# A six-stage transformer on one core: the first stage loads its own input, and TensorE gets filling products around the stage borders

## The chip, the cores and the metric

One core of a Trainium2 chip runs the whole program. The metric is the device time of one launch in microseconds; lower is better. The core's engines are TensorE (PE for products, PEld for its weight loads), VectorE (DVE), ScalarE (ACT), GpSimd (POOL) and SyncE (SP), which here issues nearly all transfers.

## The reference

`x` is 32 batches of 64 rows of 256 numbers, 2048 rows in all, in float32. Six blocks follow one another, each with a residual. `_layernorm` is the usual one, without weights.

```python
x = x + _L0_xattn_ref(_layernorm(x), ctx_1024, ctx_1024, mask, Wq, bq, Wk, bk, Wv, bv, Wo, bo)  # 16 heads, 256 keys
x = x + _L0_attn_ref(_layernorm(x), Wq, Wk, Wv, Wb, conv_q_w, conv_k_w, conv_v_w, rms_w, Wo)    # delta rule, chunks of 64
x = x + _L0_ffn_ref(_layernorm(x), sim_matrix, gates, q_proj, k_proj, v_proj, o_proj)           # 16 attention experts
x = x + _L1_xattn_ref(_layernorm(x), ctx_1024, ctx_1024, Wq, bq, Wk, bk, Wv, bv, Wo, bo)        # no mask
x = x + _L1_attn_ref(_layernorm(x))                                                             # self attention, no weights
x = x + _L1_ffn_ref(_layernorm(x), gate_w, w1, w2)                                              # top 2 of 8 experts
```

## The kernel before, in words

The residual `res.x` stays in SBUF as 16 tiles of 128 rows. The program is a row of stages: `load_residual`, `cross_attention` ("x0"), `delta_rule`, `delta_output` ("dout"), `switch_attention`, `cross_attention` again ("x1"), `self_and_route`, `moe_experts`. Each stage is a `Stage` with one `nc.Block()`: every engine has its own instruction stream in it, the streams meet only at semaphores, and at the end of the block every engine drains, the stage's semaphores are cleared and all engines meet at a barrier. So a stage starts when its slowest engine has finished the last one.

`load_residual` loads `x` in two halves (SP), then the identity `res.ident` and the 11 transfers of the first cross-attention's weights (`CrossWeights.load`), all counted by one semaphore. DVE fills `res.ones` and takes `bn_stats` of the 16 tiles.

Every stage with a layer norm starts in the same way: DVE turns the 16 statistics into mean and variance (`bn_aggr`), adds epsilon, ACT takes the square root, DVE the reciprocal (`norm_scales_vector`, `norm_scales_scalar`), and only then `normalise` writes the first tile `xn`, which PE transposes.

In `cross_attention` the order of the steps on each engine is written out by hand in `CROSS_ORDERS`; `in_order` walks it, and "K0.2" in it is step K, part 0, of the tile two ahead. The first steps of a tile are x (transpose), Q, K0, K1 (keys, from `ctxT`, which SP loads tile by tile), W0, S0 (scores), W1. ACT copies Q and K out of PSUM, DVE copies W (`x_values`), and all of x, Q, K, W share one PSUM bank, `stage_ps`, so each waits for the copy of the one before. With a mask, DVE first makes `unmask` from the transferred mask (`keep`), ahead of the first `normalise`. Then every engine waits for all 11 weight transfers.

`delta_rule` starts with turn 0, project 0, turn 1, project 1, sums 0, gram 0, turn_v 0, turn 2, project 2. Turn of a tile waits until DVE has done the six pieces of the convolution (`delta_pre`) of the tile before, since both use `qk_ps`.

`self_and_route` runs self attention over pairs of tiles, then a chain of small DVE steps picks two experts a row, counts them (products with `before` and `ones`) and inverts the placement: 32 products of `in_place` with `tagged` on PE, released by DVE in four groups of eight. `moe_experts` gathers rows, multiplies by `w1` and `w2`.

## Time and profile before

| what | value |
|---|---|
| device time, 3 runs | median 1855.49 us (1854.89 to 1859.39) |
| the profiled execution | 1851.46 us, its span 1849.6 us |
| mean granted TensorE clock | 0.954 of full speed |
| PE busy | 1701.4 us, 92% of the span |
| PEld busy | 1274.9 us, 69% |
| DVE, ACT, POOL busy | 968.9, 626.0, 347.1 us |

The span runs from the first to the last instruction; the profiled execution's own time is 1.9 us longer. A granted clock of 1.00 is TensorE's upper level (2.4 GHz), 0.50 its lower one (1.2 GHz). The profile puts the stages at about 0 to 12.8 us (load), to 336.5 (x0), to 602.1 (delta), to 636.5 (dout), to 1131.2 (switch), to 1462.6 (x1), to 1538.8 (self and route), and to the end (experts).

### The profile page before, as it was taken

How to read it: one execution, taken by the hardware profiler on the slowest of the kernel's cores; microseconds unless marked ns; L12 is line 12 of the kernel's file. 1: busy time of each engine (PE TensorE's matmuls, PEld its weight loads, DVE VectorE, ACT ScalarE, POOL GpSimd, SP SyncE). 2: the span in 40 equal slices, each digit the busy share in tenths (PEclk: the TensorE clock that was granted, in tenths of full speed). 3: DMA queues.
4: the chain of work that ended last, by engine and by line, in shares of the span. 5: the costliest groups of instructions: out<-in, count | busy, mean ns of one | idle time of the engine just before them, and what ended most of it. 6: DMA issues, size and time to landing. Idle time of an engine off the chain costs nothing. (4 is left out here: it accounts for less than half of the span.)

```text
span 1849.6 us, 42949 instructions
## 1 busy us (share of the span) xinstructions
PE 1701.4 (92%) x16848; PEld 1274.9 (69%) x16848; DVE 968.9 (52%) x2757; ACT 626.0 (34%) x1882; POOL 347.1 (19%) x426
## 2 busy tenths in 40 slices
PE   4999999589998699999999996999999767999997
PEld 2777777489998455555555553677777557999996
DVE  3666666456764557676776763565655570111110
ACT  2666666334443200000000001666666531111111
POOL 1111111145563000000000001111111012333332
PEclk9999999789999789999999997999999877999999
DMA  3010101600000100000000000101015024666652
GB/s 113 25 36 25 36 25 37 184 3 3 3 4 3 36 1 0 1 1 1 1 1 1 1 1 23 35 25 36 25 36 199 7 86 157 188 175 177 189 169 64
DMA packets 55988, 98.57 MB, mean 53 GB/s; under 512 B 8048, under 2 KB 33008, under 8 KB 55792
## 3 DMA queue, kind: packets, MB, share of 16 engines
q1 hardware_dynamic: 48112, 86.39, 14.6%
q0 software_dynamic: 7680, 9.45, 3.0%
q8 instruction: 137, 2.24, 0.5%
q14 instruction: 59, 0.48, 0.1%
HBM read 87.43 MB, written 9.44 MB: 52 GB/s over the span
## 5 line engine op out<-in xcount | busy, mean ns | idle before, releaser
L1154 PE MATMUL switch_m_ps<-switch_held_wqkv,switch_xnT 128*128 128x384 f32 x1024 | 362.9, 493 | 0.0
L1154 PEld LDWEIGHTS switch_m_ps<-switch_held_wqkv,switch_xnT 128*128 128x128 f32 x1024 | 190.8, 193 | 137.2 <-issue 47.7
L1313 DVE SCALAR_TENSOR_TENSOR switch_qkv<-switch_m_ps,switch_route,switch_qkv 128x384 f32<-128x384 f32 x240 | 148.1, 617 | 113.8 <-PE switch_m_ps L1154 112.3
L388 PE MATMUL x_turn_ps<-res_ident,x_probs 128*128 128x128 f32 x1024 | 151.6, 281 | 5.2 <-ACT x_probsT L460 2.4
L1807 PEld LDWEIGHTS moe_h_ps<-moe_xsT,moe_w 128*128 128x128 f32 x1280 | 151.4, 194 | 1.9
L1807 PE MATMUL moe_h_ps<-moe_xsT,moe_w 128*128 128x128 f32 x1280 | 151.5, 278 | 0.0
L1817 PE MATMUL moe_y_ps<-moe_held_w,moe_hiddenT 128*128 x640 | 144.6, 379 | 0.0
L388 PEld LDWEIGHTS x_turn_ps<-res_ident,x_probs 128*128 128x128 f32 x1024 | 115.1, 144 | 39.4 <-issue 20.5
L1371 DVE SCALAR_TENSOR_TENSOR res_x<-switch_o_ps,switch_route,res_x 128x256 f32<-128x256 f32 x256 | 123.8, 484 | 33.8 <-PE switch_o_ps L1193 26.7
L360 PE MATMUL x_stage_ps<-x_ctxT,x_weights_wk 128*128 128x512 f32 x256 | 131.1, 636 | 5.3 <-ACT x_queries L431 3.0
L448 ACT ACTIVATE x_probs<-x_masked,x_negpeak 128x256 f32<-128x256 f32 x256 | 126.7, 498 | 16.7 <-DVE x_negpeak L527 16.6
L1193 PE MATMUL switch_o_ps<-switch_held_wo,switch_headT 128*128 128x512 f32 x256 | 130.6, 604 | 0.6 <-ACT switch_headT L1232 0.4
L1840 ACT ACTIVATE moe_hiddenT<-moe_h_ps 128x512 f32<-128x512 f32 x80 | 47.8, 597 | 245.2 <-PE moe_h_ps L1807 245.2
L1817 PEld LDWEIGHTS moe_y_ps<-moe_held_w,moe_hiddenT 128*128 128x128 f32 x640 | 118.6, 190 | 14.5
L368 PE MATMUL x_stage_ps<-x_weights_wv,x_ctxT 128*128 128x256 f32 x512 | 124.8, 387 | 2.4 <-ACT x_keysT L437 1.6
L448 ACT ACTIVATE x_probs<-x_score_ps,x_negpeak 128x256 f32<-128x256 f32 x256 | 118.1, 475 | 10.3 <-DVE x_negpeak L522 10.3
L527 DVE CUSTOM_DVE_ANT_0 x_masked<-x_score_ps,x_unmask 128x256 f32<-128x256 f32 x256 | 96.8, 416 | 40.9 <-PE x_score_ps L378 40.7
L474 POOL TENSOR_TENSOR x_share<-x_inverse,x_weights_rowhead 128x256 f32<-128x256 f32 x64 | 39.5, 617 | 415.1 <-DVE x_inverse L545 415.1
L460 ACT ACTIVATE x_probsT<-x_turn_ps 128x512 f32<-128x512 f32 x128 | 76.4, 597 | 97.1 <-PE x_turn_ps L388 96.2
L534 DVE COPY x_probsT<-x_turn_ps 128x512 f32<-128x512 f32 x128 | 87.3, 682 | 36.6 <-PE x_turn_ps L388 35.2
L368 PEld LDWEIGHTS x_stage_ps<-x_weights_wv,x_ctxT 128*128 128x128 f32 x512 | 93.3, 192 | 19.0 <-ACT x_keysT L437 4.7
L492 POOL MEMSET x_values<- 128x2048 f32 x4 | 7.2, 1820 | 506.8 <-POOLq L45 506.8
(278 smaller groups left out, 2609.3 us busy)
## 6 DMA issues: line engine op xcount, KB each, us to landing
moe_w<-in_L_ffn_w SPq DMA_DIRECT2D x40, 1024.0 KB, 6.0
x_ctxT<-in_ctx_T SPq DMA_DIRECT2D x32, 512.0 KB, 3.7
moe_held_w<-in_L_ffn_w SPq DMA_DIRECT2D x1, 8192.0 KB, 27.1
res_x<-in_x SPq DMA_DIRECT2D x2, 1024.0 KB, 6.7
switch_held_wo<-in_L_ffn_o_proj SPq DMA_DIRECT2D x1, 2048.0 KB, 17.8
out<-res_x SPq DMA_DIRECT2D x8, 256.0 KB, 2.4
rows<-self_normed SPq DMA_DIRECT2D x8, 256.0 KB, 2.1
moe_xs<-rows,moe_held_source POOLq DMA_INDIRECT x40, 5.5
```

The lines of the kernel that those rows point to most:

```text
L360: mm = nc.tensor.matmul(stage_ps[:, :], wk[:, k, n * P:(n + 1) * P], ctxT[p][:, k, :], start=k == 0, stop=k == KC - 1)
L368: mm = nc.tensor.matmul(stage_ps[:, i * DIM:(i + 1) * DIM], ctxT[p][:, k, at:at + P], wv[:, k, :], start=k == 0, stop=k == KC - 1)
L388: mm = nc.tensor.transpose(turn_ps[j][:, at:at + P], probs[n // BPT][:, 2 * j + i, n % BPT, k * P:(k + 1) * P], res.ident[:])
L448: ins = nc.scalar.activation(probs[n][:, j, b, :], scores, ACT.Exp, bias=negpeak[n][:, j, b:b + 1], scale=1.0 if mask is None else -1.0, a ...
L527: ins = nc.vector.tensor_tensor_reduce(masked[n][:, j, b, :], score_ps[j][:, b * KEYS:(b + 1) * KEYS], unmask[:, :], 1.0, HUGE, ALU.add, A ...
L534: nc.vector.tensor_copy(probsT[:, n, 0:2, :, :].rearrange("p r k q -> p (r k q)"), turn_ps[0][:, :]).then_inc(s.turned[0], 1)
L1154: mm = nc.tensor.matmul(m_ps[e % M_BANKS][:, 0:3 * FFN_HEAD], xnT[:, u, k, :], wqkv[:, e, k, :], start=k == 0, stop=k == KC - 1)
L1193: nc.tensor.matmul(o_ps[n % O_BANKS][:, :], headT[:, :], wo[:, O_PER * n:O_PER * (n + 1), :].rearrange("p e c -> p (e c)"), start=True, st ...
L1313: ins = nc.vector.scalar_tensor_tensor(qkv[u % 2][:, :], product, weight, qkv[u % 2][:, :], ALU.mult, ALU.add)
L1371: nc.vector.scalar_tensor_tensor(row(res.x, t), o_ps[n % O_BANKS][:, i * DIM:(i + 1) * DIM], route[:, t, e:e + 1], row(res.x, t), ALU.mult ...
L1807: mm = nc.tensor.matmul(h_ps[n][:, f * P:(f + 1) * P], w1[j % EXPERT_WEIGHTS][:, k, at:at + P], xsT[j % 2][:, k, :], start=k == 0, stop=k ...
L1817: mm = nc.tensor.matmul(y_ps[j % 2][:, 0:DIM], hiddenT[j % 2][:, f, :], res.w2[:, bass.ds(e * FC + f, 1), :].rearrange("p a d -> p (a d)") ...
```

## The change

1. `load_residual` goes, with its block and barrier. The first cross-attention does its work. SP issues tiles 0 and 1 of `x`, the identity, the three transfers that Q needs, the two that K needs, the first `ctxT`, the other 14 tiles of `x` in two transfers, the six other weights, the mask, the second `ctxT`.
2. DVE does statistics and norm of tiles 0 and 1 first, then `xn` 0 and 1. All else (`unmask`, the statistics of 14 tiles, their norm) is in `once()`, right after `xn` 1. ACT's second square root stands ahead of its first exponential.
3. The single weight semaphore becomes three, and each engine waits for one only ahead of the first step that reads those weights.
4. `keep_busy` puts filling products into PE's stream: `count` float32 products of a 128x128 square by itself, into a PSUM bank that is free at that point and is written anew before anyone reads it. Nothing reads the results, and no semaphore is added but the one wait shown.

| place in PE's stream | count |
|---|---|
| x0: head (of `ones`), end | 8, 7 |
| delta: head, after project 0, after sums 0, end | 9, 24, 10, 8 |
| dout: head, end | 16, 8 |
| switch: after the products with `sim_sq`, end | 6, 8 |
| x1: head, end | 16, 7 |
| self: head, after the last pair, after the counts | 9, 10, 28 |
| experts: head | 24 |

```diff
+def keep_busy(nc, square, bank, count):
+    for _ in range(count):
+        nc.tensor.matmul(bank[:, 0:P], square[:], square[:], start=True, stop=True)
...
+                if x is not None:
+                    of_x = x.rearrange("(t p) d -> p t d", p=P)
+                    part = slice(*FIRST_TILES)
+                    sp.dma_start(res.x[:, part, :], of_x[:, part, :]).then_inc(s.x_loaded[0], 16)
+                    sp.dma_start(res.ident[:], ident).then_inc(s.ident, 16)
+                    w.load_for_queries(sp)
+                    w.load_for_keys(sp)
                 for t in range(TILES):
                     if t >= 2:
                         sp.wait_ge(s.full, 1 + max(turns[kind, t - 2, n] for kind in "KW" for n in range(2)))
                     sp.dma_start(ctxT[t % 2][:], source[:, :, t * CTX_ROWS:(t + 1) * CTX_ROWS]).then_inc(s.ctx[t % 2], 16)
-                    if t == 1 and mask is not None:
+                    if t == 0 and x is not None:
+                        for i, tiles in enumerate(OTHER_TILES):
+                            part = slice(*tiles)
+                            sp.dma_start(res.x[:, part, :], of_x[:, part, :]).then_inc(s.x_loaded[1 + i], 16)
+                        w.load_others(sp)
+                    if t == 0 and mask is not None:
...
-                pe.wait_ge(s.weights, 16 * CrossWeights.LOADS)
+                if x is None:
+                    keep_busy(nc, res.ident, score_ps[0], 16)
+                else:
+                    pe.wait_ge(s.ones, 1)
+                    keep_busy(nc, res.ones, score_ps[0], 8)
                 in_order(orders["tensor"], step)
+                keep_busy(nc, res.ident, score_ps[0], 7)
...
                     elif what == "E":
+                        if (u, n, j) == (0, 0, 0) and x is not None:
+                            norm_scales_scalar(nc, res, act, s.var, s.std, (FIRST_TILES[1], TILES), 2)
...
+                def once():
+                    if mask is not None:
+                        dve.wait_ge(s.unmask, 2)
+                        dve.wait_ge(s.mask, 32)
+                        nc.vector.copy_predicated(unmask[:, :], keep[:, :], zeros[:, :]).then_inc(s.unmask, 1)
+                        dve.wait_ge(s.unmask, 3)
+                    if x is not None:
+                        for i, tiles in enumerate(OTHER_TILES):
+                            first_stats(1 + i, tiles)
+                        norm_scales_vector(nc, res, chain, s.var, s.std, s.rstd, (FIRST_TILES[1], TILES), 2)
...
                         normalise(nc, res, xn[:, :], u).then_inc(s.xn, 1)
+                        if u == 1:
+                            once()
...
                         mm.then_inc(s.projected, 1)
+                        if u == 0:
+                            keep_busy(nc, res.ident, y_ps[0], 24)
...
+                pe.wait_ge(s_exp, PAIRS_OF_TILES)
+                keep_busy(nc, res.ident, score_ps[0], 10)
                 pe.wait_ge(s_both, 1)
...
                 mm.then_inc(s_counts, 1)
+                keep_busy(nc, res.ident, score_ps[0], 28)
```

## Rows read from the trace of the kernel before

**Rows 1.** Page, busy table and clock line (40 slices of the span, tenths).
```profile
PE 1701.4 (92%) x16848; PEld 1274.9 (69%) x16848; DVE 968.9 (52%) x2757; ACT 626.0 (34%) x1882; POOL 347.1 (19%) x426
...
PEclk9999999789999789999999997999999877999999
```

**Rows 2.** Timeline of the entry: start us, length us, engine, line, what, count, idle before.
```profile
6.25 2.71 DVE L175 BATCH_NORM_STATS2 res_stats<-res_x 128x6 f32<-128x256 f32 x8 [5.25 <-DMA res_x<-in_x]
...
18.86 0.45 DVE L561 COPY_PREDICATED x_unmask<-x_keep,x_zeros 128x256 f32<-128x256 int32 x1 [2.98 <-DMA x_keep<-in_mask]
19.34 0.41 DVE L100 TENSOR_SCALAR x_xn<-res_x,res_mean_var,res_rstd 128x256 f32<-128x256 f32 x1
...
21.16 2.05 PE L354 MATMUL x_stage_ps<-x_xnT,x_weights_wq 128*128 128x128 f32 x8 [0.61 <-DVE x_xnT L505]
...
23.99 3.78 PE L360 MATMUL x_stage_ps<-x_ctxT,x_weights_wk 128*128 128x512 f32 x4 [0.78 <-ACT x_queries L431]
...
33.11 1.99 PE L368 MATMUL x_stage_ps<-x_weights_wv,x_ctxT 128*128 128x256 f32 x8 [0.78 <-ACT x_keysT L437]
...
35.14 0.76 DVE L513 TENSOR_TENSOR x_values<-x_stage_ps,x_weights_bv 128x256 f32<-128x256 f32 x2 [13.80 <-PE x_stage_ps L368]
```

**Rows 3.** Transfer view: issues, KB each, us from issue to landing.
```profile
out<-res_x SPq DMA_DIRECT2D x8, 256.0 KB, 2.4
...
x_keep<-in_mask SPq DMA_DIRECT2D x2, 64.0 KB, 4.3
```

**Rows 4.** Windows view of one microsecond of the load (last columns: clock, transfers, GB/s).
```profile
9.00:10.00 1.00, 0.00 (x0) 0.00 (x0) 0.77 (x3) 0.00 (x0) 0.00 (x0) 1.00 1.09 383
```

**Rows 5.** Timeline, end of x0 and start of delta.
```profile
333.38 1.10 PE L416 MATMUL x_stage_ps<-x_weights_wo,x_outT 128*128 128x256 f32 x4 [0.63 <-DVE x_outT L540]
...
335.05 0.43 DVE L553 BATCH_NORM_STATS2 res_stats<-res_x 128x6 f32<-128x256 f32 x1
...
336.59 1.20 DVE L84 BATCH_NORM_AGGREGATE res_mean_var<-res_stats 128x2 f32<-128x6 f32 x16 [1.12 <-PEq L45]
...
339.13 0.66 PE L697 MATMUL delta_qk_ps<-res_ident,delta_xn 128*128 128x128 f32 x2 [4.65 <-DVE delta_xn L100]
```

**Rows 6.** Timeline, first tiles of delta.
```profile
351.56 0.66 PE L697 MATMUL delta_qk_ps<-res_ident,delta_xn 128*128 128x128 f32 x2 [6.61 <-DVE delta_pre L861]
...
352.69 2.07 PE L704 MATMUL delta_qk_ps<-delta_xnT,delta_weights_wq 128*128 128x128 f32 x8 [0.47 <-ACT delta_xnT L773]
...
361.81 1.13 PE L724 MATMUL delta_gram_ps<-delta_qkvT 64*64 64x128 f32 x16 [2.99 <-DVE delta_row_scale L871]
```

**Rows 7.** Timeline, start of dout.
```profile
606.33 1.09 PE L936 MATMUL dout_turn_ps<-res_ident,dout_normed 128*128 128x128 f32 x4 [7.44 <-DVE dout_normed L972]
...
608.10 3.78 PE L945 MATMUL dout_out_ps<-dout_wo,dout_normedT 128*128 128x256 f32 x8 [0.69 <-ACT dout_normedT L957]
```

**Rows 8.** Windows view: length, busy us (count) of PE, PEld, DVE, ACT, POOL, clock.
```profile
1135.00:1152.10 17.10, 14.05 (x26) 6.94 (x26) 0.44 (x2) 3.29 (x5) 1.87 (x3) 0.50 0.04 14
1465.40:1473.00 7.60, 6.18 (x48) 4.06 (x48) 1.93 (x7) 4.67 (x13) 0.00 (x0) 0.50 0.01 2
1522.10:1536.10 14.00, 13.94 (x64) 13.72 (x64) 4.36 (x6) 0.00 (x0) 0.00 (x0) 0.50 0.00 0
1544.20:1551.60 7.40, 6.12 (x28) 5.75 (x29) 0.85 (x2) 0.60 (x1) 0.00 (x0) 0.51 0.80 313
```

**Rows 9.** Timeline, start of x1.
```profile
1133.60 1.32 DVE L100 TENSOR_SCALAR x_xn<-res_x,res_mean_var,res_rstd 128x256 f32<-128x256 f32 x1
```

**Rows 10.** Timeline, end of the pairs and the routing.
```profile
1499.24 0.96 PE L1524 MATMUL self_logit_ps<-moe_held_gate,self_normedT 128*128 128x8 f32 x8
...
1520.84 4.63 DVE L1712 TENSOR_TENSOR self_in_place<-moe_held_places,self_slot_place 128x1024 f32<-128x1024 f32 x4
...
1522.12 13.94 PE L1546 MATMUL self_turn_ps<-self_tagged,self_in_place 128*128 128x80 f32 x64 [9.59 <-DVE self_in_place L1712]
```

**Rows 11.** Chain of waits in order of time (start us, length us), in the experts.
```profile
1603.40 3.57 PE moe_h_ps L1807 x32
```

More of the change, by code:

```diff
@@ L77, in row, with norm_scales_vector, norm_scales_scalar @@
     return tensor[:, bass.ds(t, 1), :].rearrange("p a c -> p (a c)")
[L80 to L83 removed]
+def norm_scales_vector(nc, res, chain, s_var, s_std, s_rstd, tiles=(0, TILES), nth=1):
+    part = slice(*tiles)
+    for t in range(*tiles):
         chain.step(nc.vector.bn_aggr(res.mean_var[:, t, :], res.stats[:, t, :]))
     chain.settle()
[L86 to L95 removed]
+    nc.vector.tensor_scalar(res.rstd[:, part, 0], res.mean_var[:, part, 1], LN_EPS, None, ALU.add).then_inc(s_var, 1)
+    chain.eng.wait_ge(s_std, nth)
+    nc.vector.reciprocal(res.rstd[:, part, 0], res.std[:, part]).then_inc(s_rstd, 1)
+    chain.eng.wait_ge(s_rstd, nth)
+def norm_scales_scalar(nc, res, act, s_var, s_std, tiles=(0, TILES), nth=1):
+    part = slice(*tiles)
+    act.wait_ge(s_var, nth)
+    nc.scalar.activation(res.std[:, part], res.rstd[:, part, 0], ACT.Sqrt).then_inc(s_std, 1)
 def normalise(nc, res, out, t):
@@ L149, in pair_of @@
     return tensor[:, bass.ds(PAIR * u, PAIR), :]
[L153 to L176 removed]
+FIRST_TILES = (0, 2)
+OTHER_TILES = ((2, 9), (9, TILES))
 HEADS, HEAD = 16, 16
@@ L309, in cross_attention @@
         s = Resident()
-        s.weights = w.loaded
+        s.x_loaded = [st.sem(f"x_loaded{i}") for i in range(1 + len(OTHER_TILES))]
+        s.ident, s.ones, s.first_stats = st.sem("ident"), st.sem("ones"), st.sem("first_stats")
         s.ctx = [st.sem(f"ctx_loaded{i}") for i in range(2)]
@@ L344, in step @@
                     if what == "x":
+                        if u == 0 and x is not None:
+                            pe.wait_ge(s.ident, 16)
                         pe.wait_ge(s.xn, u + 1)
@@ L497, in _, with first_stats @@
             def _(dve):
+                def first_stats(i, tiles):
+                    dve.wait_ge(s.x_loaded[i], 16)
+                    for t in range(*tiles):
+                        nc.vector.bn_stats(res.stats[:, t, :], res.x[:, t, :]).then_inc(s.first_stats, 1)
+                    dve.wait_ge(s.first_stats, tiles[1])
+                def once():
[8 more added lines that the diff above has]
+                        norm_scales_vector(nc, res, chain, s.var, s.std, s.rstd, (FIRST_TILES[1], TILES), 2)
                 def step(what, u, n=0, j=0):
@@ L553, in step @@
                         nc.vector.bn_stats(row(res.stats, u), row(res.x, u)).then_inc(s.stats, 1)
-                norm_scales_vector(nc, res, Chain(dve, s.chain), s.var, s.std, s.rstd)
+                chain = Chain(dve, s.chain)
+                if x is None:
+                    norm_scales_vector(nc, res, chain, s.var, s.std, s.rstd)
+                else:
+                    nc.vector.memset(res.ones[:], 1.0).then_inc(s.ones, 1)
+                    first_stats(0, FIRST_TILES)
+                    norm_scales_vector(nc, res, chain, s.var, s.std, s.rstd, FIRST_TILES)
                 if mask is not None:
@@ L1925, in perceiver @@
                     cross_attention(nc, res, "x0", a["ctx_T"], cross[0], a["mask"],
-                                    delta.load if "d" in stages else nothing)
+                                    delta.load if "d" in stages else nothing, a["x"], a["ident"])
                 held = Stage(nc, layer, "switch_held")
```

99 lines of the change are left out of this document (50 added, 49 removed).

## The prediction

> **What bounds the kernel now.** I read the page first. TensorE is busy 92% of the span; the clock line shows where even that hides time: a handful of slices with 7s or 8s, all at stage borders and in the routing [rows 1]. The windows view tells what those are: at the start of x1 TensorE works 14.05 of 17.1 us at a granted clock of 0.50, in the routing 13.94 of 14.0, in the experts' first 7.4 us 6.12 [rows 8]. So the kernel is TensorE-bound, at half speed just after each pause. At the entry the page's clock reads 1.00, but the products say otherwise: eight 128x256 records take 1.99 us when TensorE is at the upper level and 3.78 at the lower [rows 2, 7], and the entry's Q and K products take 2.05 and 3.78, as in the slow stretch [rows 2]. The timeline shows a second loss there: TensorE has nothing to do until 19.9 us, because `normalise` comes after the load stage, a barrier and a mask that landed at 18.86 [rows 2].
>
> **Entry.** The first transpose waits for two tiles of x (256 KB) in place of everything. Such a transfer takes 2.4 us when nothing else runs [rows 3]; the first 1 MB landed at 6.25 [rows 2]. Issued at 0.7, two tiles land between 3.1 and 6.2; I take 3.5, near the row of equal size. Two `bn_stats` are 0.7 (2.71/8 each) [rows 2]. From `bn_aggr` to transpose the start of delta takes 2.5 (336.59 to 339.13), of which sixteen aggregations are 1.20 [rows 5]; two of them and two memsets more give about 2.0. With 0.5 for fresh waits: 6.7 against 19.9, so -13.2 (bounds -10.5 and -13.6).
> What then decides is `once()`. Behind it on DVE is the copy of W0 (`x_values`), and behind that copy W1 on TensorE, which shares `stage_ps`. Its first wait is the mask, which now stands behind 4.0 MB; at 383 GB/s [rows 4] from 3 us on that is 13.5, and some 18 issues of 0.5 us plus 4.3 to land [rows 3] are 14 to 15. Then 0.5 for the predicated copy [rows 2], 14 statistics (4.7), 14 aggregations (1.05), and about 1.0 for root and reciprocal: done at 21.3 to 22.3. The W0 copy is due at 35.14 - 13.2 = 21.9; DVE used to idle 13.8 us there [rows 2], and nearly all of it is spent. Price 0 to 0.5 as I see it; each microsecond that the mask is later costs one. ACT's second root waits on the same chain, ahead of exponentials that come 2 us later. Net entry -12.8. The split weight semaphores cost nothing: K's and W's transfers have 4 to 8 us more than Q's. The 8 products of `ones` run while TensorE waits for x; they are over by 5 us and I give them nothing, since idle time follows.
>
> **What a filling product costs.** A 128x128 float32 product is two records; 32 records are 3.57 us [rows 11], so 0.223 us each, and about 0.43 at the lower level (3.78/1.99 [rows 7, 2]).
>
> **Ends of stages.** TensorE must drain before the barrier. x0's last product ends at 334.48, DVE at 335.48 [rows 5]; seven fillings end at 336.04, 0.56 late. The same subtraction at the four others gives 0, 0.3, 0.3 and 0.6. Sum +1.7.
>
> **Heads of stages.** The barrier takes about 1.1 us [rows 5], about 2 into x1. With products on both sides of it, I expect the clock to stay up. Then:
> - delta: 9 fillings (2.0) fit in the 2.5 us that the norm takes [rows 5]. Project 0 and 1 (28 records) took 4.6 and 5.25, where the upper level needs 24 x 0.11 + 0.5 = 3.2; with the transposes (0.66 to 0.44, twice) -3.9. The 24 after project 0 take 5.4 in a pause of 6.61 that DVE's convolution makes; the 10 after sums 0 take 2.2 in one of 2.99 [rows 6]. Cover 1.2 and 0.8; at the lower level they'd be 10.3 and 4.3 and cost 3.7 and 1.3. Tiles 2 and 3 have no fillings and the same pauses: between 0 and -4.4, I take -1.0.
> - dout: 16 (3.6) in some 4.2 us between barrier and 606.33. The first output step 3.78 to 1.99, two transposes of 1.09 to 0.66 [rows 7, 2]: -2.5.
> - switch: its 6 are hidden by ACT, which keeps the first transposed tile waiting; a pause follows, so no gain. 0; the phase of the clock can move it by 4 either way.
> - x1: 16 (3.6) end at 1134.8; the first transpose waits for `xn`, which runs from 1133.60 for 1.32 us [rows 9]. Everything in the slow stretch [rows 8] halves: x 0.2, Q 0.9, K0, K1 and W0 1.8 each (3.78 to 1.99): -6.5.
> - self: 9 (2.0) in 2.8. Its slow stretch is 6.18 busy in 7.6 [rows 8], but DVE and ACT steps lie between, and those short products may not hold the clock: 0 to -2.5, I take -1.0.
> - routing: 10 and 28 fillings. The 28 (6.2, with the first dozen slow 8.7) run under DVE's chain, in a pause of 9.59 [rows 10]. Then 32 products (64 records) took 13.94 at 0.50 [rows 8, 10]. At the upper level no row has them; nearest are eight records limited by their weight loads, 0.96 or 0.12 each [rows 10], so 7.7. DVE delivers four groups in 4.63 us [rows 10], ahead of that. -6.2; bound 0 if the clock falls back at once. The count products before: 0 to -1.2, left at 0.
> - experts: 24 (5.4) against gathers that land 5.5 us after the barrier. No filling closes the stage before, and some 2.7 us of copies and barrier lie between; part may run slow and still fit, since the second gather is due 1.9 later. The first 4.8 us of `moe_h` (within [rows 8]) halve: -2.4, less 0.2: -2.2.
>
> **The sum.** -12.8 + 1.7 - 3.9 - 1.0 - 2.5 - 6.5 - 1.0 - 6.2 - 2.2 = -34.4. The profiled execution took 1851.46; 1817.1 in its terms. The median of the runs is 4.0 above it, so 1821 in theirs.
>
> On the clock the trace has TensorE at one of two levels, lower after pauses. The Trainium skill, page "TensorE: Matmul & The Clock Gate", section "Part 1: The HAM clock gate", says the same, "the default state is throttled, and activity releases the throttle", and adds that for modelling the ramp penalty is under 1% of a typical kernel's span. By that, all clock terms together would stay under 18.5 us where mine are 23.3, and the time would be above 1826. The rows of this case speak against the page's figure, with 14 us at 0.50 in the routing alone.
>
> **Rivals.**
> - *The clock falls in the border pauses.* The fillings of the heads then start at the lower level and are over late: 1.4 in delta, 2.8 in dout, 3.2 in x1, 1.1 in self, 3 in the experts (count x 0.43 against the pauses above); what follows them is still fast. 11.5 less gain: 1832. For it: 1131.2 to 1135 is already at the lower level in the old trace. Against: fillings now end a stage and begin the next. 0.11. It is also how the page's rule would come out here.
> - *The 80-column products don't hold the clock.* They never raised it in 14 us of full occupation [rows 8]. Then 3.5 to 6.2 are lost: 1825 to 1827. 0.12.
> - *The entry is bound by `once()`* or by late tiles of x: mask at 18 in place of 14.5 costs 3: 1824. 0.04.
> - *Fillings stay at the lower level throughout* and stick out: the 11.5 above, 5 in delta's middle, 2.4 in the routing, about 9 at the stage ends, and no gain from the clock: +28 against -12.8, so 1871. It decides the sign by more than the bound once fillings stick out by over 18. Against it: delta's projections, products of the same kind, raised the clock within 4 us. 0.03.
> - Forecast: 0.70, own range 1810 to 1829.
>
> **Range and chances.** Runs of this kernel spread by 0.24%, so below 0.3% (5.6 us) I call it no change. Low end: tiles 2 and 3 of delta (-3.4), self (-1.5), switch (-4), counts (-1.2), the profile's own lower level (-3): 1808. High end: the falling clock at the borders, and some entry loss: 1836. Faster 0.95, same 0.02, slower 0.03.
>
> **What would show it.** The first `x_xn` on DVE near 6 us, W0's copy near 22 with no wait before it longer than 1 us; clock 1.00 from 1131's counterpart on through K0, K1 and W0 at 1.99; first project of delta about 3.2 us, TensorE's idle before turn 1 near 1 us; L1546's counterpart 7 to 8 us long; TensorE the last into barriers by under 0.6. Wrong if a block of fillings is followed by a late first product, if the clock in the windows after a barrier is 0.5, or if `x_values` waits for statistics.

## The result, and the profile after

The changed kernel takes 1831.24 us (median of four runs, 1827.73 to 1833.31) against 1855.19 beside it (four runs, 1853.61 to 1859.39): a ratio of 0.987, 95% interval 0.9847 to 0.9894. It is faster by 24 us of medians; from one profiled execution to the other it is 1851.46 to 1832.46, or 1849.6 to 1830.7 in spans, 18.9 us. The forecast was 1821, and 34.4 us in the profile's terms. So the sign and the outer range (1808 to 1836) held and the size didn't: the time lies above the forecast's own range (1810 to 1829). By the profiled executions 15.5 us of expected gain are missing, and the question is where they went. (By medians it is 10: the profiled execution of before was 4 us faster than its median, that of after 1.2 slower.)

The page comes first (compare [rows 1]): TensorE busier, and a granted clock of 0.973 over the span where it was 0.954.

```profile
PE 1739.8 (95%) x17244; PEld 1315.5 (72%) x17244; DVE 968.6 (53%) x2759; ACT 625.4 (34%) x1883; POOL 346.6 (19%) x426
...
PEclk8999999999999889999999999999999988999999
```

The clock line of after still has 8s at its start, in the 14th and 15th slices (dout and the head of the switch) and in the 33rd and 34th (self-attention, routing and the start of the experts). The span cut at the table load with which ScalarE opens each stage shows what each stage gave; the last column of the table is a kernel that comes below, the changed one without its filling products.

| stage, us | before | after | gained | forecast | without fillings |
|---|---|---|---|---|---|
| first cross-attention, with the load | 336.56 | 330.24 | 6.3 | 12.2 | 327.72 |
| delta | 265.58 | 262.27 | 3.3 | 4.9 | 267.62 |
| dout and switch | 529.05 | 528.93 | 0.1 | 1.9 | 528.95 |
| second cross-attention | 331.39 | 325.07 | 6.3 | 5.9 | 327.70 |
| self-attention and routing | 75.39 | 73.08 | 2.3 | 7.2 | 75.31 |
| experts | 311.63 | 311.11 | 0.5 | 2.2 | 312.00 |

(The forecasts are the terms of the sum, less what the closing block of the stage was to cost. Each column is one execution. Two columns can differ without an edit: before's x1 and that of the kernel without fillings have the same steps and are 3.7 us apart.)

**The entry.** Timeline of the entry after; the rows of before are [rows 2].

```profile
5.76 0.23 DVE L102 TENSOR_SCALAR x_xn<-res_x,res_mean_var,res_rstd 128x256 f32<-128x256 f32 x1
...
8.10 2.27 SPq L249 DMA_DIRECT2D x_weights_wo<-in_L_xattn_Wo  x1
...
14.85 3.78 PE L374 MATMUL x_stage_ps<-x_ctxT,x_weights_wk 128*128 128x512 f32 x4 [0.84 <-ACT x_keysT L462]
...
18.31 0.66 DVE L539 COPY_PREDICATED x_unmask<-x_keep,x_zeros 128x256 f32<-128x256 int32 x1 [10.73 <-DMA x_keep<-in_mask]
...
19.47 3.73 PE L384 MATMUL x_stage_ps<-x_weights_wv,x_ctxT 128*128 128x256 f32 x8 [0.84 <-ACT x_keysT L462]
23.13 1.15 PE L394 MATMUL x_score_ps<-x_keysT,x_qspread 32*128 32x256 f32 x16
...
25.64 0.76 DVE L565 TENSOR_TENSOR x_values<-x_stage_ps,x_weights_bv 128x256 f32<-128x256 f32 x2
...
26.45 3.65 PE L384 MATMUL x_stage_ps<-x_weights_wv,x_ctxT 128*128 128x256 f32 x8 [2.17 <-DVE x_values L565]
...
31.00 0.44 PE L357 MATMUL x_stage_ps<-res_ident,x_xn 128*128 128x128 f32 x2 [0.90 <-DVE x_values L565]
...
33.96 3.78 PE L374 MATMUL x_stage_ps<-x_ctxT,x_weights_wk 128*128 128x512 f32 x4 [0.71 <-ACT x_queries L454]
```

The first norm runs at 5.76 and not at 19.34: that part came as forecast. Three rows are new. The mask landed at 18.31 (forecast 14 to 15): the issue of Wo alone took SP 2.27 us, Wv's just before took as long, and the mask's issues stood behind them. So the chain of `once()` ended late and W0's copy ran at 25.64, 2.4 us after its products; W1, behind it, found TensorE idle for 2.17. And W0, W1 and the next tile's K0 took 3.73, 3.65 and 3.78, where W0 before took 1.99 [rows 2] at the same distance from the first product. It was not one long slow stretch: behind W0 the 16 score products took 1.15, as before, and the windows view has the clock at 0.54 for W1, at 1.00 for tile 1's transpose and at 0.50 for its K0. The gain had been 13.7 us at K1 (28.55 before, 14.85 after) and was 7.95 at tile 1's transpose (38.95 before, 31.00 after).

What W0's slow time cost shows in kernels of the experiments whose entry is the same, line for line. Here is routing_42:

```profile
17.47 1.99 PE L384 MATMUL x_stage_ps<-x_weights_wv,x_ctxT 128*128 128x256 f32 x8 [0.84 <-ACT x_keysT L462]
...
25.86 3.78 PE L384 MATMUL x_stage_ps<-x_weights_wv,x_ctxT 128*128 128x256 f32 x8 [5.32 <-DVE x_values L565]
```

W0 took 1.99 there and in four more (1.97 in experts_12, dout_26, no_ends and close_4), and W1 still started between 25.30 and 26.28, behind waits of 5.32 to 5.45 us. W0's copy came 7.3 us after the mask's landing (17.18 to 18.31) in each of the six. So the chain behind the mask set W1's start, and W0's 1.7 us lay inside that wait. W1 was slow in all six (3.60 to 3.78), and in the kernel without fillings (3.34 after 2.95 us of waiting). In before, mask_first, entry_tight and best_a to best_c, where TensorE waited for it at most 1.48 us, it took 1.99 or 2.00.

**Delta and dout.** Timeline, heads of the two stages (compare [rows 5 to 7]).

```profile
330.27 2.25 PE L1467 MATMUL delta_y_ps<-res_ident 128*128 128x128 f32 x18 [0.92 <-PEq L45]
...
333.99 1.16 PE L757 MATMUL delta_qk_ps<-delta_xnT,delta_weights_wq 128*128 128x128 f32 x8 [0.54 <-ACT delta_xnT L832]
...
337.14 5.61 PE L1467 MATMUL delta_y_ps<-res_ident 128*128 128x128 f32 x48
...
343.88 0.41 PE L750 MATMUL delta_qk_ps<-res_ident,delta_xn 128*128 128x128 f32 x2 [1.14 <-DVE delta_pre L920]
```

```profile
592.55 3.81 PE L1467 MATMUL dout_out_ps<-res_ident 128*128 128x128 f32 x32 [1.32 <-PEq L45]
...
598.26 0.63 PE L995 MATMUL dout_turn_ps<-res_ident,dout_normed 128*128 128x128 f32 x4 [1.91 <-DVE dout_normed L1033]
...
599.58 3.53 PE L1004 MATMUL dout_out_ps<-dout_wo,dout_normedT 128*128 128x256 f32 x8 [0.69 <-ACT dout_normedT L1018]
```

Delta's first two tiles went by the plan: nine fillings at 0.25 each, then projections of 0.11 a record, 24 fillings in the pause, and 1.14 us of idle time before turn 1 (forecast near 1). Tiles 2 and 3, which have no fillings, were projected at the lower level as before. Dout did not go by the plan. Its 16 fillings ran at the upper level and were over at 596.36, but `dout_rms_w`, the 512-byte weights that VectorE multiplies into `dout_wo` first, held VectorE until 596.78; TensorE stood idle for 1.91 us, and the first output step took 3.53.

**The second cross-attention** (compare [rows 8, 9]): fillings at the upper level, no wait behind them, and K0 at 1.98 in place of 3.78.

```profile
1121.47 3.81 PE L1467 MATMUL x_score_ps<-res_ident 128*128 128x128 f32 x32 [1.80 <-PEq L45]
...
1128.17 1.98 PE L374 MATMUL x_stage_ps<-x_ctxT,x_weights_wk 128*128 128x512 f32 x4 [0.78 <-ACT x_queries L454]
```

**Routing and experts** (compare [rows 8, 10]).

```profile
1494.27 6.50 PE L1467 MATMUL self_score_ps<-res_ident 128*128 128x128 f32 x56
1504.04 13.64 PE L1620 MATMUL self_turn_ps<-self_tagged,self_in_place 128*128 128x80 f32 x64 [3.27 <-DVE self_in_place L1786]
1519.62 8.10 PE L1467 MATMUL moe_h_ps<-res_ident 128*128 128x128 f32 x48 [1.95 <-PEq L45]
1527.57 0.38 PE L1869 MATMUL moe_x_ps<-res_ident,moe_xs 128*128 128x128 f32 x2
...
1529.59 7.31 PE L1881 MATMUL moe_h_ps<-moe_xsT,moe_w 128*128 128x128 f32 x64
```

The 28 fillings ended at 1500.77. For 3.27 us TensorE then waited for VectorE, and the 32 products of 80 columns took 13.64 us, as good as before (13.94). In the experts the fillings took 8.10 us and not 5.4; the first hidden products ran fast (7.31 us for 64 records, 9.63 before) but began 10.0 us after the stage's start (1519.59), and 8.65 before (1537.97 to 1546.62): what the clock gave, the late start took.

### The profile page after: what moved, and what is told of

It reads as the page before. It is cut to its first block and busy times, and to the rows that moved or that the text cites. A ratio compares the mean times of both kernels' runs of the same rounds, so it can differ in the third digit from the quotient of the medians.

```text
span 1830.7 us, 43727 instructions
## 1 busy us (share of the span) xinstructions
PE 1739.8 (95%) x17244; PEld 1315.5 (72%) x17244; DVE 968.6 (53%) x2759; ACT 625.4 (34%) x1883; POOL 346.6 (19%) x426
```

## The experiments

Eleven kernels, each against the kernel before on the same chip. Where I compare two of them I go by the stages of their profiled executions, since the runs of one kernel differ by up to 0.7%; and a stage with one code differs between executions too, by 3.7 us in x1 (experiment 1) and 3.5 in the first cross-attention (end of the next section). (`keep_busy(..., n)` is n products of 128x128, two records each.)

**1. No filling products at all.**
```
 def keep_busy(nc, square, bank, count):
-    for _ in range(count):
+    for _ in range(0):
```


> The changed kernel with every block of filling products left out (the count in keep_busy is 0); the load, norm and semaphore edits stay. It splits the 19.0 us that the profiled executions gained into entry and fillings. Theory A (the trace of the changed kernel): the first cross-attention gave 6.3 by itself and the heads of x1, delta and self the rest, so without fillings delta should start near 330, x1 should again take its slow start (K0, K1 and W0 at 3.78) and the time be about 1851.5 - 6.3 - 0.6 = 1845. Rival B: the entry's gain was hidden under what the fillings cost there (W0 and W1 at 3.7); then delta starts near 326 and the time is near 1841. Rival C: the fillings at the ends of stages cost more than 0.6, and the time is below 1840.

Measured: 1842.54, ratio 0.9945 (0.9928 to 0.9962). The other edits are worth 10 us of 1854.5 by ratio, the fillings the rest. The first cross-attention takes 327.72 us, between A's 330 and B's 326: it is 2.5 *shorter* without fillings. The mask landed at 17.36, a microsecond earlier than in after, so W1 started a microsecond earlier, and tile 1's scores took 1.15 in place of 2.09; whether the fillings had to do with either is not shown. In the other stages the fillings are worth 5.35 (delta), 0.0 (dout and switch), 2.6, 2.2 and 0.9 (table above). One thing nobody expected is in the head of x1, which is line for line that of before apart from the names:

```profile
1132.19 3.48 PE L374 MATMUL x_stage_ps<-x_ctxT,x_weights_wk 128*128 128x512 f32 x4 [0.78 <-ACT x_queries L454]
1136.51 1.98 PE L374 MATMUL x_stage_ps<-x_ctxT,x_weights_wk 128*128 128x512 f32 x4 [0.84 <-ACT x_keysT L462]
```

The clock came up within K0. Before, Q, K0, K1 and W0 were all at the lower level [rows 8]. The same products, after pauses of 7.7 and 7.3 us, were at the lower level for 17 us in one kernel and for 8 in the other, and the stage is 3.7 us shorter for it. So of the 6.3 us that x1 gave against before, 3.7 came without any filling.

**2. The mask ahead of the other tiles of x.**
```
                     sp.dma_start(ctxT[t % 2][:], ...)
+                    if t == 0 and mask is not None:
+                        for half in range(2):
+                            sp.dma_start(keep[...], mask).then_inc(s.mask, 16)
                     if t == 0 and x is not None:
                         for i, tiles in enumerate(OTHER_TILES): ...
                         w.load_others(sp)
-                    if t == 0 and mask is not None: ...
```


> The changed kernel with the two transfers of the mask issued right after the first tile of the context, ahead of fourteen tiles of x and the other weights, in place of behind them. In the changed kernel the mask landed at 18.3 and W0's copy ran at 25.64, 2.5 after its products. Theory A: the mask is what made the chain of statistics late; it lands near 9, the statistics are bound by the tiles of x (near 15), W0's copy runs at 23 to 23.5, and delta starts 2.2 to 2.5 earlier than at 330.27. Rival B: the tiles of x land at 17 or later, as they share the engines with everything else, and under 1 us is gained. Rival C: the lower clock of the entry's products gives part back or adds to it, so that the gain is 2.3 plus or minus 3, and W0 or W1 take 1.99 or 3.78 by their place in time and not by the wait.

Measured: 1825.10, ratio 0.9861 (0.9831 to 0.9892); first cross-attention 321.95, 8.3 less than after.

```profile
9.01 0.45 DVE L539 COPY_PREDICATED x_unmask<-x_keep,x_zeros 128x256 f32<-128x256 int32 x1 [1.75 <-DMA x_keep<-in_mask]
...
13.29 4.80 DVE L532 BATCH_NORM_STATS2 res_stats<-res_x 128x6 f32<-128x256 f32 x14 [3.83 <-DMA res_x<-in_x]
...
18.07 1.97 PE L384 MATMUL x_stage_ps<-x_weights_wv,x_ctxT 128*128 128x256 f32 x8 [1.80 <-issue]
...
20.24 0.75 DVE L565 TENSOR_TENSOR x_values<-x_stage_ps,x_weights_bv 128x256 f32<-128x256 f32 x2 [0.36 <-PE x_stage_ps L384]
```

The mask landed at 9.0, the statistics ran at 13.29, when the tiles were there, and W0's copy came 0.2 after its products. That is A's mechanism, at more than its price of 2.2 to 2.5: the copy came 5.4 earlier than in after, W1 behind it took 1.99 in place of 3.65, and that is all of the 7.05 us by which tile 1's transpose came earlier. (K1 and W0 at 1.98 and 1.97 are what let the copy move by 5.4 and not 2.3. They were as fast in the five kernels with after's entry, whose W1 started 1.2 us earlier at most.) Tile 1's K0 at 1.98 and its scores at 1.15 give 2.7 more, as C had allowed for; some of it is gone by the stage's end. W0 now waits 1.80 us for the semaphore of the six other weights, the last of which, `fold`, landed at 18.0.

**3. 42 fillings in the routing.** Edit: `keep_busy(nc, res.ident, score_ps[0], 28)` becomes 42.

> The changed kernel with 42 filling products in place of 28 ahead of the 32 products of 80 columns in the routing. With 28 TensorE stood idle for 3.27 us between the last filling and the first of those products, and they took 13.64 us, as without fillings (13.94). Theory A: the idle 3.27 us let the clock fall; 14 more fillings at 0.23 close it, the products take 7 to 8 us, and the time falls by about 6. Rival B: products of 80 columns don't hold the upper level, however they are led in: 12.5 to 13.9 again, and no gain. Rival C: the fillings stick out at the lower level by more than 1 us ahead of the products: slower by that.

```profile
1495.82 9.62 PE L1467 MATMUL self_score_ps<-res_ident 128*128 128x128 f32 x84
1505.59 7.37 PE L1620 MATMUL self_turn_ps<-self_tagged,self_in_place 128*128 128x80 f32 x64
```

Windows view of those products (clock in the third column from the end):

```profile
1505.60:1512.80 7.20, 7.20 (x64) 7.20 (x64) 4.33 (x6) 0.00 (x0) 0.00 (x0) 1.00 0.00 0
```

Measured: 1825.15, ratio 0.9849 (0.983 to 0.9869). The fillings end right at the first product, the 32 products take 7.37 us at a clock of 1.00, and self-attention with routing is 66.84 us, 6.2 less than after. Theory A: the forecast's -6.2 was there to be had, and 3.27 us without work had taken nearly all of it. (This profile's dout is 3.1 us longer than after's: there the idle time behind the fillings was 2.38, and two output steps took 3.78.)

**4. 12 fillings in the experts.** Edit: `keep_busy(nc, res.ident, h_ps[0], 24)` becomes 12.

> The changed kernel with 12 filling products in place of 24 at the head of the experts' stage. The 24 took 8.10 us from 1519.62, in part at the lower level, and the first transpose ran at 1527.57, where the gather, by its time of before (5.54 after its issue at 1520.37), would have landed at 1525.9. Theory A: the fillings stuck out by 1.6 us and set the start; with 12 the first transpose runs at the gather's landing, and the first hidden products start 1.5 earlier, but if the clock falls in between they lose up to 2.3 (4.8 us of them at the lower level). Rival B: the second gather (7.4 us after its issue, 5.9 before) sets the start, and it has nothing to do with the fillings: nothing gained, up to 2.3 lost to the clock. Rival C: it was the clock alone that the fillings gave, and 12 give the same: -1.5.

```profile
1518.85 5.46 PE L1467 MATMUL moe_h_ps<-res_ident 128*128 128x128 f32 x24 [1.94 <-PEq L45]
1525.08 0.44 PE L1869 MATMUL moe_x_ps<-res_ident,moe_xs 128*128 128x128 f32 x2 [0.77 <-DMA moe_xs<-rows,moe_held_source]
1527.00 0.44 PE L1869 MATMUL moe_x_ps<-res_ident,moe_xs 128*128 128x128 f32 x2 [1.48 <-DMA moe_xs<-rows,moe_held_source]
1527.28 8.94 PE L1881 MATMUL moe_h_ps<-moe_xsT,moe_w 128*128 128x128 f32 x64
```

Measured: 1831.63, ratio 0.9881 (0.9864 to 0.9897), experts 310.99. The first transpose did come at the landing of its rows, 6.2 us after the fillings' start in place of 7.95. But the first hidden products start 8.4 us after the fillings' start (10.0 in after), held by the second gather, and lose what they won to the clock: 8.94 us in place of 7.31. A has it, both its 1.5 us and its loss; the sum is nothing.

**5. 26 fillings at the head of dout.** Edit: `keep_busy(nc, res.ident, out_ps[0], 16)` becomes 26.

> The changed kernel with 26 filling products in place of 16 at the head of the dout stage. With 16 they were over 1.9 us before the first transpose (596.36 to 598.26), since dout_rms_w landed 3.8 us after its issue (2.3 before), and the first output step again took the lower level (3.53). In four profiled executions with 16 fillings dout_rms_w took 3.6 to 4.3 us, in the two without 2.3 and 2.6. Theory A: the idle 1.9 us let the clock fall, and ten more fillings (2.2) bridge it: first output step 1.99, transposes 0.6, dout 1.9 to 2.5 shorter than the changed kernel's (35.05 from 592.51 to the switch). Rival B: the fillings themselves delay the transfer; with 26 it lands later still, so that dout gains under 1. Rival C: the step stays at 3.78 whatever stands before it. Time by A 1829, by B and C 1831.

```profile
591.72 6.04 PE L1467 MATMUL dout_out_ps<-res_ident 128*128 128x128 f32 x52 [1.31 <-PEq L45]
...
598.89 1.99 PE L1004 MATMUL dout_out_ps<-dout_wo,dout_normedT 128*128 128x256 f32 x8 [0.69 <-ACT dout_normedT L1018]
```

Measured: 1826.31, ratio 0.9859 (0.9828 to 0.9889). `dout_rms_w` took 3.9 us again, but now TensorE worked through it, and the first step took 1.99. Dout and switch took 525.7, 3.2 less; dout by itself 37.57 in place of 39.12, so about half of that is dout's own and the rest shows in the switch. A.

Rival B can be judged without a run of its own. Over thirteen traces `dout_rms_w` landed 2.2 to 2.6 us after its issue in six (before, no_fillings, no_ends, entry_tight, best_b, best_c) and 3.6 to 4.5 in seven; fillings stand at that head in four of the six, so they aren't what delays it. What goes with the delay is a transfer of instructions: the transfer view of that stretch lists one packet on the instruction queue in all seven late traces, in one of the early ones (best_c, where it ran after 583 us and `dout_rms_w` had landed at 581.8) and in none of the other five. The Trainium skill says of the transfer engines ("DMA: Bandwidth & Descriptors", section "Queues, rings and completion order") that each takes turns between the queues that have work for it, a whole packet at a time; the traces are in keeping with it, though none of these runs moved that packet alone, so the cause of the delay is not shown.

**6. No fillings at the ends of stages.** The four calls are removed (7, in both cross-attentions, and 8, 8 and 8).

> The changed kernel without the four blocks that close stages (7 in both cross-attentions, 8 in delta, dout and the switch); those at the heads stay. Theory A: the barrier takes about 1.5 to 2 us, and without products ahead of it the clock falls before the head's fillings, which then run at 0.43 to 0.47 each: 16 of them take 7 us in place of 3.8, the first transpose of x1 is 3 us late, and the time is 4 to 8 above the changed kernel's. Rival B: the heads' fillings raise the clock by themselves within 4 us and the closing ones only delay the barrier; 0.2 to 0.6 a stage is gained, in all 1 to 2 us, and the time is 1829 to 1830.

```profile
1119.62 5.44 PE L1463 MATMUL x_score_ps<-res_ident 128*128 128x128 f32 x32 [3.55 <-PEq L45]
1124.89 0.38 PE L357 MATMUL x_stage_ps<-res_ident,x_xn 128*128 128x128 f32 x2
```

Measured: 1825.41, ratio 0.9843 (0.9819 to 0.9867), no slower than after. TensorE stands idle for 3.55 us over the barrier, the clock falls, and the head's 32 records take 5.44 us in place of 3.81 (A's first half). But they raise it again themselves, before they are over, and the first transpose of x1 runs 5.3 us after the stage's start in place of 3.8. What follows is at the upper level, and the stage's 325.03 equals after's 325.07. The first cross-attention and delta are 1.0 and 0.3 longer than after's; dout and switch are 3.2 shorter, but there `dout_rms_w` landed after 2.2 us; self-attention with routing and the experts are 1.4 and 2.0 shorter, and of the blocks taken out only the one that closes x1 borders on them. A's loss of 4 to 8 us is refuted. B's mechanism is what the rows show, but the time is below its 1829 to 1830 by more than its sum explains; against the changed kernel the closing blocks give about what they cost.

**7. A tighter entry.** On top of experiment 2 (shortened, and the comments are not in the code):
```
-    QUERY_LOADS, KEY_LOADS, OTHER_LOADS = 3, 2, 6
+    QUERY_LOADS, KEY_LOADS, VALUE_LOADS, OTHER_LOADS = 3, 2, 2, 4    # Wv and bv apart
-OTHER_TILES = ((2, 9), (9, TILES))
+OTHER_TILES = ((2, 4), (4, TILES))    # second part after M(0, 0, 3)
-                    keep_busy(nc, res.ones, score_ps[0], 8)
+                    keep_busy(nc, res.ones, score_ps[0], 12)
+    if u == 0 and x is not None and (what, n) in HELD:    # x 1, Q 3, K0 2, K1 2
+        keep_busy(nc, res.ident, score_ps[0], HELD[what, n])
```


> The changed kernel with the mask ahead, as in mask_first, and three more edits of the entry: Wv and bv are loaded ahead of the other tiles of x and have a semaphore of their own; the statistics are taken in two parts, tiles 2 and 3 after the second norm and the other twelve after the fourth peak step of tile 0; and 12 products of ones stand ahead of the first transpose, and 1, 3, 2 and 2 filling products behind the first tile's x, Q, K0 and K1. Theory A (the entry is bound by the clock and then by these two waits): the clock is up before K0, K0, K1 and W0 take 1.98 each, W0 starts near 15 (18.07 with the mask alone ahead), and delta starts 2 to 4 us earlier than mask_first's 321.95. Rival B: the transfers bind: tiles 2 and 3 or Wv land after 15, and under 1 us is gained. Rival C: the twelve late statistics (5 us of VectorE) hold up tile 0's peaks by as much as the rest gives: no gain or a loss up to 2.

```profile
1.05 5.49 PE L1482 MATMUL x_score_ps<-res_ones 128*128 128x128 f32 x24 [1.05 <-DVE res_ones L626]
...
9.49 1.98 PE L381 MATMUL x_stage_ps<-x_ctxT,x_weights_wk 128*128 128x512 f32 x4
...
23.62 4.01 DVE L543 BATCH_NORM_STATS2 res_stats<-res_x 128x6 f32<-128x256 f32 x12
...
24.00 3.55 PE L381 MATMUL x_stage_ps<-x_ctxT,x_weights_wk 128*128 128x512 f32 x4 [0.72 <-ACT x_queries L465]
...
31.07 0.42 DVE L592 CUSTOM_DVE_ANT_0 x_masked<-x_score_ps,x_unmask 128x256 f32<-128x256 f32 x1
```

Measured: 1818.88, ratio 0.9819 (0.9802 to 0.9835). K0, K1 and W0 take 1.98, 1.99 and 2.00, W0 starts at 15.13, and tile 1's transpose runs at 21.04 (mask_first 23.95). Then C comes in: the twelve late statistics and their root hold VectorE from 23.62 to 31.07, 2.03 of it waiting for ScalarE, which had a table to load, and TensorE waits 1.60 us for ScalarE's probabilities at 33.28. The other half of the loss is not C's: K0 of tile 1 took 3.55 in place of 1.98. Of 2.9 us, 0.8 is left at the stage's end (321.11). (The median fell by more than that, for reasons outside the entry: this profile has `dout_rms_w` landed after 2.2 us, and dout and switch at 525.6.)

**8. Four fillings to close the routing**, on top of experiment 3.
```
                 mm.then_inc(s_inverted, 1)
+                keep_busy(nc, res.ident, score_ps[0], 4)
```


> The kernel with 42 fillings in the routing, and four more behind the last product of 80 columns, which closes the self-attention stage. In routing_42 the experts' fillings, 1.94 us after those products, took 7.22 for 24 (0.30 each, so in part at the lower level), and the first gathered rows were transposed at 1521.96, 7.1 us after the barrier. Theory A: four fillings (0.9) lie under the three copies of VectorE (0.7) that follow the products, keep the clock up over the barrier, and the 24 then take 5.4: the first transpose runs at the gather's landing (5.5 to 6.3 after its issue), 1 to 1.3 us earlier; the second gather (8.3 after the barrier) still sets the first hidden products, so 0.3 to 1.0 is gained. Rival B: the clock falls over the barrier anyway, and the stage's end is 0.2 to 0.5 later: a loss of that.

```profile
1517.31 5.59 PE L1467 MATMUL moe_h_ps<-res_ident 128*128 128x128 f32 x48 [1.01 <-PEq L45]
...
1526.44 0.44 PE L1870 MATMUL moe_x_ps<-res_ident,moe_xs 128*128 128x128 f32 x2 [1.57 <-DMA moe_xs<-rows,moe_held_source]
```

Measured: 1827.48, ratio 0.9858 (0.984 to 0.9877). The 24 fillings take 5.59 us, so the clock did stay up over the border. Nothing came of it: the gathers landed at 7.1 and 9.1 us after the fillings' start, and the stage took 310.1 (309.2 in routing_42), the one before it 66.0 (66.8): 376.1 for both in either kernel. So here and in experts_12 the transfers set the start of the experts. It is not always so: in entry_tight the fillings took 8.15 us, and both gathers had landed when TensorE was through with them and the first transpose. (x1 took 330.25 us in this profile, 5.2 more than in after with the same code: its K0 took 3.57 behind 16 fillings at the upper level, where after's took 1.98, and the rest came by its end.)

**9, 10. The gains together, without closing blocks**; and with fillings behind the first two gram products of delta. best_a is experiments 3, 5, 6 and 7, with seven statistics in each part and the last root and reciprocal put off to tile 1's exponentials and tile 4's norm. best_b adds:
```
                         mm.then_inc(s.gram, 1)
+                        if u < 2:
+                            keep_busy(nc, res.ident, y_ps[0], (8, 13)[u])
```


> All that has paid so far, and no filling products at the ends of stages: the entry of entry_tight, but with statistics of seven tiles before and seven after the first peaks, and with the root and reciprocal of the last seven put off to tile 1's exponentials and tile 4's norm; 42 fillings in the routing; 26 at the head of dout. If the gains of the stages add up, as their profiled lengths say: first cross-attention 8.5 to 11 below the changed kernel's 330.24, dout with switch 3.2, routing 6.2, ends of stages 0 to 2: 1830.7 - 18 to 22, a span near 1810 and a median near 1811 (1807 to 1815). Rival: the stages' gains depend on where the clock stands when a stage begins, so they don't add: 1815 to 1820.

> best_a with 8 filling products behind tile 0's gram products in delta and 13 behind tile 1's. In the changed kernel TensorE stands idle for 2.19 and 3.46 us there, and projects tiles 2 and 3 at the lower level (5.8 and 5.1 us, where 3.3 is the upper one's). Theory A: with the pauses filled tiles 2 and 3 are projected in 3.3 us and delta is 2 to 4.3 us shorter than its 262.3. Rival B: VectorE's convolution and masks set the pace of these tiles (it released both transposes), and the faster projections only wait longer: delta 0 to 1 shorter, or longer by what sticks out (up to 1).

```profile
349.16 1.16 PE L780 MATMUL delta_qk_ps<-delta_xnT,delta_weights_wq 128*128 128x128 f32 x8 [0.47 <-ACT delta_xnT L856]
```

Measured: 1814.84, ratio 0.9796 (0.9782 to 0.9811), and 1812.74, ratio 0.9781 (0.9767 to 0.9794). Delta falls from 261.4 to 258.6 by the 21 fillings: A of best_b, whose row shows tile 2's projection at the upper level. (In the nine profiles that have the other fillings of delta and not these it took 261.0 to 262.6.) best_a's span is 1811.0 where near 1810 was forecast, and its median just inside its range; but one stage did not give its gain, and its trace says where:

```profile
579.87 7.67 PE L1487 MATMUL dout_out_ps<-res_ident 128*128 128x128 f32 x52 [3.30 <-PEq L45]
587.38 0.60 PE L1017 MATMUL dout_turn_ps<-res_ident,dout_normed 128*128 128x128 f32 x4
```

Dout's 26 fillings, without a closing block ahead of them, start at the lower level, take 7.67 us (8.19 in best_b, 6.04 in dout_26) and stick out by about 2. Dout and switch took 528.7 and not 525.7.

**11. The closing blocks put back** into best_b.

> best_b with the four blocks that close stages put back. In best_a and best_b, without them, the 26 fillings of dout took 7.67 and 8.19 us (6.04 in dout_26, which has them) and the first transpose ran 7.5 and 8.0 us after the barrier in place of 5.9; delta's first transpose ran 3.75 after it (2.77 in the changed kernel). Theory A: the closing blocks are what starts a head at the upper level, and are worth their 0.2 to 0.6 a stage only where a long block of fillings stands tight behind the barrier; dout is 1.6 to 2.1 shorter, delta 0.4 to 1.0, the other stages 0.2 to 0.6 longer each: 1809.5 to 1811.5 by the median (best_b 1812.7). Rival B: they're worth nothing here either, as against the changed kernel (no_ends was no slower): 1812.5 to 1814.5.

```profile
PEclk9999999999999989999999999999999999999999
```

Measured: 1808.63, ratio 0.9768 (0.9749 to 0.9788), the fastest of all: 45 us under the kernel before on its chip, and some 19 by ratio (0.9768 against 0.987) under the changed one. Dout's fillings took 6.04 us again, dout and switch 526.7 (529.5 in best_b), delta 257.4 (258.6): A. The median is below A's range, since the experts, which it counted no gain for, are 2.5 shorter too: their second gather landed 1.1 earlier, and the hidden products took 7.31 behind a wait of 0.69, where in best_b the fillings ran at the upper level, were over 2.10 us ahead of the first gather, and the hidden products took 8.65. The intervals of best_b and best_c overlap, so it is the stages that tell them apart and not the times.

## Why the prediction came out as it did

**The sign and the mechanism held, the size didn't.** TensorE bounds the kernel, and the fillings do keep or bring back the upper level: delta's first two tiles, x1's head and the experts' hidden products ran at it as forecast. The missing 15.5 us are 5.9 in the first cross-attention, 1.6 in delta, 1.8 in dout and switch, 4.9 in self-attention and routing and 1.7 in the experts, less 0.4 that x1 gave too much. x1's 6.3 of 5.9 is in part luck: the fillings gave 2.6 of it against the kernel without them (experiment 1). In delta, tiles 0 and 1 gave 3.5 us of the 3.9 forecast by the start of turn 2. Tiles 2 and 3, taken at -1.0, gave nothing: their projections took as long as before or longer, and best_b shows what was there, 2.8 us. Self's own -1.0 came (the last pair ended 1.0 earlier), and the count products, left at 0, gave another 1.0.

**The entry, forecast -12.8, gave -7.95 at tile 1** and, with the closing block, 6.3 at the stage's end. The term that was mis-sized is "Price 0 to 0.5" for the wait behind `once()`. The mask was put at 14 to 15 by counting issues at 0.5 us; in the trace the issues of Wv and Wo took 2.27 each, and it was 18.3. "Each microsecond that the mask is later costs one" was right: the mask was 3.3 to 4.3 late, and the chain behind it, forecast done at 21.3 to 22.3, let the copy go at 25.64 and not at 21.9. The rival (0.04) priced just that, at 3 us; it should have had a much larger chance, for the old trace already had an issue of 1.63 us behind the first two transfers of x (`res_ident`, at 1.86). What the sum did not have is what that wait brings with it: behind 2.17 us of idle time W1 ran at the lower level and cost 1.7 more, and then tile 1's K0 and scores took 2.7 more than before's. W0's own 1.7 was not lost, since its copy waited anyway. Experiment 2 gives it all back.

**Routing, forecast -6.2, gave -0.3.** The step that failed is the overlap: "The 28 (6.2, with the first dozen slow 8.7) run under DVE's chain, in a pause of 9.59". I asked whether they would stick out and not whether they would reach. They covered 6.5 us of 9.8, and the remaining 3.27 brought the lower level back for the next 13.6. The rival "80-column products don't hold the clock" names the loss that came out of this stage and the wrong cause: experiment 3 refutes it with 7.37 us at a clock of 1.00.

**Dout, forecast -2.5, gave nothing**: idle time behind the fillings again, 1.91 us of it, since a 512-byte transfer landed 1.5 us later than in the trace I had. Experiment 5 gives 3.2.

**The experts, forecast -2.2, gave -0.5.** The hidden products did gain 2.3. The fillings took 8.10 and not 5.4, as their head was at the lower level (0.67 over the block), and the second gather landed 7.4 us after its issue and not 5.9; TensorE still waited 1.37 us for it behind the fillings, so in this trace it was the gather that held the start (experiments 4 and 8 agree). The prediction's "part may run slow and still fit, since the second gather is due 1.9 later" fails in the first transpose, which came 1.7 us behind its gather by the old landing time, and by the second gather's own delay.

**The rival of the falling clock at the borders** (0.11) occurred in the changed kernel only at the experts, the one border without a closing block, as the sum had allowed for in part. Experiment 6 made it occur at the others, and its price is small except where a long block stands tight behind the barrier (best_a's dout, 2 us). Its time, 1832, was met by other ways, which is luck. It was also how the Trainium skill's ramp figure would have come out ("TensorE: Matmul & The Clock Gate", "Part 1: The HAM clock gate"). Leaving the first cross-attention out, whose waits changed too, best_c is 26.3 us under no_fillings by spans, one execution of each, and filling products are the only edit between them there: 1.4% and not under 1%, so the figure doesn't hold here. A later section of that page, "HAM oscillation — how this bites in real kernels", tells of idle gaps after which every next burst runs at the low clock; the routing agrees, with 3.27 us of waiting and 13.64 of slow products behind it.

**What stays open.** What decides when the clock comes up. The same head of x1 took 3.7 us more in one kernel than in another, and the first cross-attention of best_a, best_b and best_c took 318.5, 322.0 and 321.5 with one code but for best_c's closing block. The place where these part is tile 1's K0:

```profile
24.76 1.98 PE L388 MATMUL x_stage_ps<-x_ctxT,x_weights_wk 128*128 128x512 f32 x4 [0.72 <-ACT x_queries L471]
```

```profile
24.78 3.78 PE L388 MATMUL x_stage_ps<-x_ctxT,x_weights_wk 128*128 128x512 f32 x4 [0.71 <-ACT x_queries L472]
```

The first is best_a's, the second best_c's. The waits ahead of it (0.90, 0.68 and 0.72 us, against 0.91, 0.67 and 0.71) are the same, and the 7 closing fillings come 290 us later. So between short waits the clock falls in one execution and not in the next, and the gains given for the first cross-attention are good to some 3.5 us only. And why SP's issues at the entry took 0.5 us in one place and 2.27 in another wasn't tried by itself.

## What to carry to other kernels

Count filling work to the *end* of the wait it bridges, with the wait's worst landing, and not only up to the point where it would stick out: a gap of 1.9 or 3.3 us behind the last filling gave back all or nearly all that the fillings had bought, while the two blocks that were lengthened to cover it (routing_42, dout_26) delayed what follows by 0.2 us at most. Where a chain of small transfers is moved up behind large ones, cost it from the slowest issue in the trace, and put first what the longest chain waits for. And judge such edits stage by stage, from several traces: a head of one code took 3.7 us more in one trace than in another.

## What the runs showed of the hardware that I had not expected

- Products of 80 columns (128x80, K = 128) hold the upper level as well as wide ones: 64 records in 7.37 us at 1.00, against 13.64 to 13.94 at 0.50, when no idle time stands ahead of them.
- A head of products that start at the lower level brings the clock up by itself: 32 records in 5.44 us after 3.55 us of idle time (3.81 at the upper level) in no_ends. The 24 records of ones in entry_tight took 5.49 us, 0.46 a product, so at the lower level to their end; the Q products at 7.58 then took 1.13, at the upper one.
- Yet products with short waits between them can stay at the lower level for longer (17 us at before's x1), or fall back to it: in after's entry the scores at 23.13 ran at the upper one (16 records in 1.15), W1 at a clock of 0.54 (after 2.17 us of waiting), transpose and Q from 31.00 at 1.00 and 0.98, K0 at 0.50 (33.96, after 0.71). With the same waits and a transpose and Q at the upper level ahead of it, tile 1's K0 took 1.98 in three traces and 3.41 to 3.78 in eight.
- The clock column of a kernel's first microseconds is not to be trusted: it reads 1.00 through after's K0, K1 and W0 (10.23 to 23.20), which took 3.78, 3.78 and 3.73, as at a clock of 0.50.
- A 512-byte transfer landed in 2.2 to 2.6 us in six traces and in 3.6 to 4.5 in seven; experiment 5 tells what went with it.
